# A transformer block: heads in batches of three units, and the maximum rows sent by SyncE in place of GpSimd

## The chip, the cores and the metric

The kernel runs on one core of a Trainium2 chip, in one launch. The metric is the device time of one execution in microseconds (us). The engines are TensorE (PE, matmuls; PEld is its weight load), VectorE (DVE), ScalarE (ACT), GpSimd (POOL) and SyncE (SP, which here does nothing but issue DMAs).

## The reference, cut to what matters

A block of an encoder over 77 context tokens and a decoder over 2 x 2048 tokens, 512 wide, 16 heads of 32. The part that matters here is the decoder's causal self-attention:

```python
yn = _ln(y, dec_n1_s, dec_n1_b)
y = y + _mha(yn, yn, dec_sa_in_w, ..., sb)      # B=2, T=2048, H=16, head size 32
# in _mha, for each of 2 x 16 heads:
scores = q @ k.T / sqrt(32) + bias              # bias: relative position, and -inf above the diagonal
attn = softmax(scores, axis=-1)
out = attn @ v
```

Projections (q, k, v), the output projection, cross attention and a feed-forward layer stand before and behind it. All is float32.

## The kernel before

Four stages follow each other: the projections with the encoder beside them, self-attention, output projection with cross attention, and the feed-forward layer. The change touches self-attention alone (`self_attention`).

**Steps.** There are 8 pairs of heads and 2 sequences, so N = 16 steps. In a step the two heads of a pair are worked on together. The queries are cut into four groups of 512 (g = 0 to 3), the keys into 16 blocks of 128.

**Units.** `SELF_ORDER` gives for each group the units in order, one letter each. F is a key block wholly below the diagonal, B one beside it (biased), D, P and J hold the blocks on the diagonal. A unit has a tile for each head (J one tile for both). For each tile TensorE computes scores into one of NST = 3 PSUM tiles `sa_st` (L1314, "scores"), VectorE adds a bias if the tile is near the diagonal (L1426, L1429), ScalarE takes the exponential into `sa_pr` (L1362), and TensorE multiplies it with the values into `sa_ov` (L1328, "values"). At a group's end ScalarE copies `sa_ov` to `sa_osb` (L1369) and SyncE stores it (L1178, `store`).

**Maxima.** The exponential needs the row maximum of the scores. It comes from a second set of products, "maximum products" (L1301), into NMB = 4 PSUM tiles `sa_mp`; VectorE reduces each (L1408 or L1411). For each group TensorE then transposes the maxima (L1297, a "turn"), VectorE negates them (L1402) into `sa_neg`, and two small DMAs put them as an extra row into the queries, `sa_q` (L1260 on GpSimd; for the first step L1185 on SyncE). These two DMAs are called "the row" of a group below. Scores of group g wait for it. There are 84 maximum products and turns a step, and they run ahead: from a certain batch of step n on they belong to step n + 1.

**Order of work.** It is written out by hand in tables. `BATCHES` cuts the units into batches. For each batch j TensorE first issues the scores of batch j + 1, with maximum products between them (how many ahead of each score is in `MAX_BEFORE[j]`; `REDUCED_BEFORE[j]` says the same for VectorE's reductions and biases), and then the values of batch j. There are 16 batches of mostly two units in a step; the maximum products of the next step begin at batch `MAX_FROM` = 6. The first step has tables of its own (`OPENING_...`). Engines run in step by semaphores; each engine's own order is fixed, so an instruction that waits holds all behind it.

**Loads.** SyncE loads what step n + 1 needs during step n (`load`, L1160 to L1170): two bias tables, then 12 DMAs of 256 KB for q and k (L1038), then v. The first six of these twelve are the half of the tokens that the step's first maximum product waits for (`landed(pe, n, "in", 6)`, L1287). In the steady steps `load(n + 1)` stands behind `store(n, 0)`, the store of group 0.

**Last step.** In it SyncE also has the softmax sums' inverses computed by VectorE (L1450, placed after batch `INVERSE_AT` = 1), stores them (L1199), waits for that, and loads them (L1065) for the stage that follows; GpSimd then works on them.

Of the kernel before, what the change touches and what calls it, by code (L numbers as in the profile page):

```python
# [39 lines left out]
GW = 512  # L40
# [97 lines left out]
def raw(ap):  # L138

    return ap.bitcast(F32)  # L140
# [244 lines left out]
def project(k, io, dr, ident, w, split, pair):  # L385
# [4 lines left out]
    with k:  # L390
# [359 lines left out]
        def _(dve):  # L750
# [130 lines left out]
            for i in range(NG):  # L881
# [4 lines left out]
                for m in range(NM):  # L886
# [23 lines left out]
                    for a in FIRST_AT.get(p, ()):  # L910
# [13 lines left out]
MAX_BEFORE = ((1, 0, 0, 4, 0), (1, 1, 0, 3, 0), (0, 1, 1, 2, 2, 0), (1, 3, 0, 1, 1), (2, 1, 1, 1, 1), (0, 0, 0, 1),  # L924
              (0, 2, 1, 1, 0), (0, 2, 1, 1, 1, 1, 0), (2, 0, 0, 3, 1), (0, 0, 4, 0), (1, 2, 0, 2, 1),
              (0, 1, 1, 2, 0), (1, 2, 1, 2, 1), (2, 0, 0, 3, 1), (1, 1, 0, 2, 2, 0, 1), (0, 0, 3, 0, 1, 1))
REDUCED_BEFORE = ((4, 0, 1), (2, 2, 1), (0, 1, 3, 2), (3, 1, 2), (6,), (0, 0, 0, 1), (3, 0, 1), (6,), (5, 0, 1),
                  (0, 4), (6,), (1, 3, 0), (7,), (4, 0, 2), (7,), (0, 0, 1, 0, 1, 3))
OPENING_MAX_BEFORE = ((3, 2, 1, 2, 2), (1, 0, 5, 2, 0), (3, 0, 1, 4, 1, 0), (1, 2, 2, 0, 2), (2, 0, 2, 0, 5),
                      (0, 0, 1, 3), (0, 0, 0, 1, 2), (1, 2, 2, 1, 1, 0, 1), (0, 1, 1, 3, 1), (1, 0, 0, 3),  # L930
                      (0, 1, 3, 0, 1), (1, 1, 1, 1, 0), (4, 3, 0, 0, 1), (2, 1, 1, 2, 0), (2, 2, 1, 0, 2, 1, 0),
                      (0, 0, 4, 0, 0, 0))
OPENING_REDUCED_BEFORE = ((6, 0, 4), (8, 0, 0), (3, 0, 3, 3), (3, 3, 1), (9,), (0, 0, 1, 3), (0, 0, 3), (8,),
                          (2, 0, 4), (1, 3), (5,), (4, 0, 0), (8,), (5, 1, 0), (8,), (0, 0, 1, 3, 0, 0))
# [144 lines left out]
def self_attention(k, name, dr, ident, weights, early, first, pair):  # L1079
# [43 lines left out]
    def is_first(n):  # L1123
        return isinstance(n.n, int) and n.n == 0
# [4 lines left out]
    with k:  # L1129
# [24 lines left out]
        def _(sp):  # L1154
# [33 lines left out]
            load(Step(0, 0, UNROLL), ahead=True)  # L1188
            row(Step(0, 0, UNROLL), 1)
# [18 lines left out]
            def slot(n, left):  # L1208
                if left == 0:
                    load_sums()  # L1210
                if is_first(n):
                    store(n, 0)
                    row(n, 2)
                    if left >= 1:
                        load(n + 1)
                    row(n, 3)
                    store(n, 1)
                    store(n, 2)
                    store(n, 3)
                else:  # L1220
                    store(n, 0)
                    if left == 0:
                        store_inverses()
                    if left >= 1:
                        load(n + 1)
                    store(n, 1)
                    if left == 0:
                        load_second()
                    store(n, 2)
                    store(n, 3)  # L1230
# [6 lines left out]
        def _(pool):  # L1237
# [17 lines left out]

            def row(n, g):
                pool.wait_ge(s["red"], NX * n + turns[g] + 2)
                pool.sem_inc(s["held"], 1)
                for h in range(2):
                    pool.dma_start(raw(qs[n.par][ROW[h]:ROW[h] + 1, h, g * GW:(g + 1) * GW]),  # L1260
                                   raw(neg[h * TT:(h + 1) * TT, g])).then_inc(s[f"row{g}"], 16)

            def slot(n, left):
                for g in range(GB):
                    if left >= 1:
                        row(n + 1, g)
            run(pool, N, slot, UNROLL)
# [13 lines left out]
        def _(pe):  # L1281
# [22 lines left out]
            def scores(n, i):  # L1304
                u, tile = tiles[i]
                g = units[u].group
                if u in opens:
                    if is_first(n):
                        pe.wait_ge(s["row"], 32 * g + 32)
                    else:  # L1310
# [73 lines left out]
        def _(dve):  # L1384
# [4 lines left out]
            def reduce(n, x):  # L1389
# [6 lines left out]
                if x in turns:  # L1396
                    g = turns.index(x)
                    if isinstance(n.n, int) and n.n == 1:
                        dve.wait_ge(s["row"], 32 * g + 32)
                    else:  # L1400
                        waits(dve, s[f"row{g}"], 32 * n - 32)
# [925 lines left out]
```

## Time and profile before

| | |
|---|---|
| median of 3 runs | 2708.72 us (2706.96 to 2712.02) |
| the profiled execution | 2708.72 us, its span 2706.8 us |
| TensorE busy | 2625.5 us (97% of the span) |
| VectorE busy | 1582.7 us (58%) |
| ScalarE busy | 1248.3 us (46%) |
| GpSimd busy | 477.1 us (18%) |

The span is the time from the first to the last instruction; 1.9 us of the execution lie outside of it. The page of the profile cuts the span into 40 slices of 68 us and gives the busy share of each engine in tenths:

```profile
PE   7999989999999999999999799899999999999998
DVE  5554358888888888888886376567633222222211
ACT  2323114555555555555555355788723322333231
PEclk9999989999999999999999899899999999999999
```

Self-attention is the long even part from slice 6 to 21. One slice is by chance about as long as one of its steps. PEclk is the clock that TensorE was granted, in tenths of the full 2.4 GHz. A busy share counts an engine as busy while an instruction is in flight; for TensorE, whose matmuls overlap, a share near 100% says that it was never empty, not that nothing can be taken out.

### The profile page before, as it was taken

Reading aid. Unit: us, or ns where it says so; the run is one execution under the profiler, and the core shown is the slowest. Engines: PE = TensorE matmul, PEld = TensorE weight load, DVE = VectorE, ACT = ScalarE, POOL = GpSimd, SP = SyncE. Lnnn points to the kernel's source line nnn. Section 1 sums busy time; section 2 is a strip of 40 time slices with the busy share of each in tenths; the row PEclk is TensorE's granted clock in tenths of the full one; section 3 lists DMA queues with packets and bytes.
Section 4 is the critical chain, followed back from the end, with each engine's and each line's share of the span. In section 5 each row is a group of like instructions: output and inputs, shape, how many; then the busy total and the mean of one; then the engine's idle time right before and its main releaser. Section 6 shows DMA issues by size and latency. Waiting matters only on the chain. (4 is left out here: it accounts for less than half of the span.)

```text
span 2706.8 us, 39657 instructions
## 1 busy us (share of the span) xinstructions
PE 2625.5 (97%) x12704; PEld 1806.2 (67%) x12704; DVE 1582.7 (58%) x3635; ACT 1248.3 (46%) x2464; POOL 477.1 (18%) x617
## 2 busy tenths in 40 slices
PE   7999989999999999999999799899999999999998
PEld 6788865555555555555554488677778888888886
DVE  5554358888888888888886376567633222222211
ACT  2323114555555555555555355788723322333231
POOL 5000013000000000000002322387563000000000
PEclk9999989999999999999999899899999999999999
DMA  7656664333333333333332596655331000000000
GB/s 231 218 189 201 201 179 100 73 73 73 74 74 74 74 74 74 74 74 74 73 73 66 149 258 210 215 175 169 128 106 47 5 27 31 31 12 19 31 16 16
DMA packets 146172, 274.99 MB, mean 102 GB/s; under 512 B 28021, under 2 KB 63349, under 8 KB 140730
## 3 DMA queue, kind: packets, MB, share of 16 engines
q1 hardware_dynamic: 136922, 256.99, 33.1%
q0 software_dynamic: 9056, 15.59, 2.0%
q8 instruction: 100, 1.64, 0.2%
q14 instruction: 94, 0.77, 0.1%
HBM read 178.11 MB, written 99.98 MB: 103 GB/s over the span
## 5 line engine op out<-in xcount | busy, mean ns | idle before, releaser
L1362 ACT ACTIVATE sa_pr<-sa_st 128x512 f32<-128x512 f32 x1088 | 593.0, 598 | 435.6 <-DVE sa_st L1429 231.0
L1328 PE MATMUL sa_ov<-sa_pr,sa_v 128*33 128x512 f32 (+3 forms) x2560 | 518.8, 535 | 0.0
L1411 DVE TENSOR_REDUCE sa_part<-sa_mp 128x1 f32<-128x512 f32 x760 | 416.6, 585 | 63.0 <-PE sa_mp L1301 62.2
L1314 PE MATMUL sa_st<-sa_q,sa_k 97*128 97x512 f32 (+3 forms) x1280 | 417.6, 385 | 6.9 <-ACT sa_pr L1362 6.1
L1301 PE MATMUL sa_mp<-sa_k,sa_q 96*128 96x512 f32 (+1 forms) x1256 | 407.4, 383 | 7.9 <-PEq L1285 5.3
L1408 DVE CUSTOM_DVE_ANT_0 sa_mp<-sa_mp,sa_ub 128x512 f32<-128x512 f32 (+1 forms) x496 | 313.3, 660 | 66.4 <-PE sa_mp L1301 60.0
L150 PE MATMUL ff_f<-sa_q,ff_w 128*128 128x512 f32 x1024 | 337.4, 391 | 2.9 <-PEq L2134 2.9
L2129 PE MATMUL ff_o<-ff_w,ca_q 128*128 128x512 f32 x1280 | 330.0, 392 | 3.7 <-DVE ca_q L2180 3.7
L1301 PEld LDWEIGHTS sa_mp<-sa_k,sa_q 96*128 96x128 f32 x1256 | 231.8, 192 | 136.5 <-DVE sa_part L1411 51.4
L2180 DVE TENSOR_TENSOR ca_q<-ca_v,ca_q 128x512 fp32r<-128x512 f32 x128 | 98.8, 772 | 380.6 <-ACT ca_q L2164 380.6
L1314 PEld LDWEIGHTS sa_st<-sa_q,sa_k 97*128 97x128 f32 x1280 | 231.6, 191 | 132.7 <-ACT sa_pr L1362 67.7
L1328 PEld LDWEIGHTS sa_ov<-sa_pr,sa_v 128*33 128x33 f32 x2560 | 127.9, 110 | 277.2 <-issue 214.1
L2129 PEld LDWEIGHTS ff_o<-ff_w,ca_q 128*128 128x128 f32 x1280 | 238.2, 188 | 55.1 <-DVE ca_q L2180 3.7
L2161 ACT ACTIVATE ca_v<-ff_f,ff_b 128x512 f32<-128x512 f32 x128 | 87.8, 686 | 384.0 <-PE ff_f L150 384.0
L1260 POOL DMA_DIRECT2D sa_q<-sa_neg x120 | 59.7, 502 | 976.2 <-DVE sa_neg L1402 963.7
L150 PEld LDWEIGHTS ff_f<-sa_q,ff_w 128*128 128x128 f32 x1024 | 192.9, 188 | 43.6 <-PEq L2134 3.3
L150 PE MATMUL ff_f<-sa_k,ff_w 128*128 128x512 f32 x512 | 199.9, 390 | 0.0
L1429 DVE TENSOR_TENSOR sa_st<-sa_st,sa_tb 128x256 f32<-128x256 f32 (+2 forms) x352 | 146.8, 444 | 41.3 <-PE sa_st L1314 41.3
L1673 ACT ACTIVATE ca_pq<-ca_s,ca_ng 128x77 f32<-128x77 f32 x512 | 117.5, 342 | 22.7 <-DVE ca_ng L1733 22.6
L150 PEld LDWEIGHTS ff_f<-sa_k,ff_w 128*128 128x128 f32 x512 | 96.6, 189 | 20.1
L150 PE MATMUL qkv_ring<-sa_k,qkv_w 128*128 128x512 f32 x384 | 97.3, 404 | 4.0 <-DVE sa_q L893 2.9
L1575 POOL TENSOR_TENSOR ca_pq<-ca_pq,ca_inv 128x308 f32<-128x308 f32 x128 | 86.7, 698 | 56.6 <-DVE ca_inv L1743 56.6
(242 smaller groups left out, 3337.5 us busy)
## 6 DMA issues: line engine op xcount, KB each, us to landing
sa_q<-scratch_q SPq DMA_DIRECT2D x96, 256.0 KB, 7.7
sa_k<-scratch_k SPq DMA_DIRECT2D x96, 256.0 KB, 8.9
scratch_q<-sao_qst SPq DMA_DIRECT2D x32, 512.0 KB, 5.6
ca_q<-scratch_q SPq DMA_DIRECT2D x32, 512.0 KB, 4.3
scratch_q<-sa_q SPq DMA_DIRECT2D x28, 512.0 KB, 8.4
scratch_k<-sa_q SPq DMA_DIRECT2D x28, 512.0 KB, 5.7
sa_v<-scratch_v SPq DMA_DIRECT2D x16, 528.0 KB, 13.3
scratch_o<-sa_osb SPq DMA_DIRECT2D x128, 66.0 KB
```

The source lines that it names most:

```text
L150: last = pe.matmul(out, s, m, start=(k == 0), stop=(k == n - 1))
L1301: pe.matmul(mp[x % NMB][:, 0:w], qs[n.par][rows, h, qb * P:(qb + 1) * P], ks[n.par][rows, h, k0:k0 + w], start=True, stop=True).then_inc(s ...
L1314: last = pe.matmul(st[i % NST][:, at:at + GW - c0], ks[n.par][:, h, kb * P:(kb + 1) * P], qs[n.par][:, h, g * GW + c0:(g + 1) * GW], start ...
L1328: last = pe.matmul(ov[64 * h:64 * h + VW, c0:GW], vs[n.par][:, kb, h, :], pr[:, u % SLOTS, slot, at:at + GW - c0], start=(u in opens), sto ...
L1362: act.activation(pr[:, u % SLOTS, tiles_of[u].index(i), 0:width(i)], st[i % NST][:, 0:width(i)], ACT.Exp, scale=SCALE).then_inc(s["exp"], 1)
L1408: dve.tensor_tensor_reduce(tile, tile, ub[n.par][:, h, GW - w:GW], 1.0, NEG, ALU.add, ALU.max, to)\
L1411: dve.tensor_reduce(to, tile, AX_X, ALU.max).then_inc(s["red"], 1)
L1429: dve.tensor_tensor(tile, tile, tb[n.par][:, h, t.table:t.table + t.biased], ALU.add).then_inc(s["bias"], 1)
L1673: last = act.activation(pq_rows[r][:, j, :], sps[n % 3][:, j * S:(j + 1) * S], ACT.Exp, bias=ng[:, r, j:j + 1])
L2129: last = pe.matmul(ops[i][:], a[:, f % 2, t], b[f], start=(f == 0 and n == 0), stop=(f == FC - 1 and n == 2))
L2161: act.activation(hf[:, f % 2, :], fps[f % 2][:], ACT.Relu, bias=b1[:, f:f + 1]).then_inc(s["relu"], 1)
L2180: dve.tensor_tensor(hl[:, f % 2, :], hf[:, f % 2, :], raw(hh[:, f % 2, :]), ALU.subtract)\
```

## The change

It has three parts. (1) Other tables: the units of a group stand in another order, batches mostly have three units (13 in a step, not 16), the next step's maximum products begin at batch 4 (`MAX_FROM`), and all four tables of counts are new. (2) The rows are issued by SyncE in all steps, between its loads and stores, and no longer by GpSimd. (3) The semaphores follow: one count for each group's row for all steps.

```diff
-SELF_ORDER = ('DPJ', 'FPFDBJF', 'FDFFBJFPFFF', 'FPJFFFFDFFFBFFF')
-BATCHES = ((3,), (2, 2, 3), (2, 2, 2, 2, 3), (2, 2, 2, 2, 2, 2, 3))
+SELF_ORDER = ('DPJ', 'FFPFDJB', 'FFFFFBFJPFD', 'FFFFFJFFBFFDFFP')
+BATCHES = ((3,), (3, 2, 2), (3, 3, 3, 2), (3, 3, 3, 3, 3))
 SLOTS = 6
-MAX_FROM = 6
-OPENING_MAX = 36
-MAX_BEFORE = ((1, 0, 0, 4, 0), (1, 1, 0, 3, 0), (0, 1, 1, 2, 2, 0), (1, 3, 0, 1, 1), (2, 1, 1, 1, 1), (0, 0, 0, 1),
...
+MAX_FROM = 4
+OPENING_MAX = 35
+MAX_BEFORE = ((1, 0, 3, 1, 1, 1, 0), (1, 2, 0, 2, 1), (0, 0, 3, 1), (0, 1, 1, 0, 0, 0, 1), (2, 1, 2, 0, 2, 1, 1),
...
             def row(n, g):
-                sp.wait_ge(s["row"], 32 * g)
-                sp.wait_ge(s["red"], turns[g] + 2)
+                sp.wait_ge(s["red"], NX * n + turns[g] + 2)
                 for h in range(2):
                     sp.dma_start(raw(qs[n.par][ROW[h]:ROW[h] + 1, h, g * GW:(g + 1) * GW]),
-                                 raw(neg[h * TT:(h + 1) * TT, g])).then_inc(s["row"], 16)
+                                 raw(neg[h * TT:(h + 1) * TT, g])).then_inc(s[f"row{g}"], 16)
...
                 if is_first(n):
+                    if left >= 1:
+                        load(n + 1)
+                    row(n, 2)
+                    row(n, 3)
+                    if left >= 1:
+                        row(n + 1, 0)
                     store(n, 0)
...
+                else:
+                    store(n, 0)
+                    if left == 0:
+                        store_inverses()
                     row(n, 2)
                     if left >= 1:
                         load(n + 1)
                     row(n, 3)
                     store(n, 1)
...
                     store(n, 2)
+                    if left >= 1:
+                        row(n + 1, 0)
+                    if left >= 1:
+                        row(n + 1, 1)
                     store(n, 3)
...
-            def row(n, g):
-                pool.wait_ge(s["red"], NX * n + turns[g] + 2)
...
-            def slot(n, left):
-                for g in range(GB):
-                    if left >= 1:
-                        row(n + 1, g)
-            run(pool, N, slot, UNROLL)
-
...
                 if u in opens:
-                    if is_first(n):
-                        pe.wait_ge(s["row"], 32 * g + 32)
-                    else:
-                        pe.wait_ge(s[f"row{g}"], 32 * n)
+                    pe.wait_ge(s[f"row{g}"], 32 * n + 32)
```

SyncE, where a steady step begins, before the change: the last store of the step before (`scratch_o<-sa_osb`), then the store of group 0, then the load (`sa_ub`, `sa_tb` are the bias tables, `sa_q`, `sa_k` the first of the twelve).

```order
L1178 DMA scratch_o<-sa_osb 33x512 [waits sa_out]
L1178 DMA scratch_o<-sa_osb 33x512
L1178 DMA scratch_o<-sa_osb 33x512 [waits sa_out]
L1178 DMA scratch_o<-sa_osb 33x512
L1160 DMA sa_ub<-scratch_sa_U 128x2x256 [waits sa_av]
L1161 DMA sa_tb<-scratch_sa_T 128x2x256
L1162 DMA sa_tb<-scratch_sa_T 128x2x128
L1038 DMA sa_q<-scratch_q 32x2x1024
```

The same place after the change (L1184 is the row):

```order
L1178 DMA scratch_o<-sa_osb 33x512 [waits sa_out]
L1178 DMA scratch_o<-sa_osb 33x512
L1178 DMA scratch_o<-sa_osb 33x512 [waits sa_out]
L1178 DMA scratch_o<-sa_osb 33x512
L1184 DMA sa_q<-sa_neg 1x4x128 [waits sa_red]
L1184 DMA sa_q<-sa_neg 1x4x128
L1160 DMA sa_ub<-scratch_sa_U 128x2x256 [waits sa_av]
L1161 DMA sa_tb<-scratch_sa_T 128x2x256
L1162 DMA sa_tb<-scratch_sa_T 128x2x128
L1038 DMA sa_q<-scratch_q 32x2x1024
```

The two DMAs of group 2's row have come between the store of group 0 and the load.

TensorE, where the first maximum product of the next step stands, before the change (values, a score, then the wait for the first six loads, `sa_in1`). It is in batch 6 of 16:

```order
L1328 MATMUL sa_ov<-sa_pr,sa_v 33x512 [waits sa_exp]
L1328 MATMUL sa_ov<-sa_pr,sa_v 33x512
L158 REGISTER_ALU
L1314 MATMUL sa_st<-sa_q,sa_k 128x512 [waits sa_exp]
L1234 ISA
L158 REGISTER_ALU [waits sa_in1]
L1301 MATMUL sa_mp<-sa_k,sa_q 128x128 [waits sa_red]
```

And after the change (L1299 is the turn, L1327 values, L1303 the maximum product), in batch 4 of 13:

```order
L1299 MATMUL sa_mp<-ident,sa_rmax 8x128 [waits sa_max]
L1327 MATMUL sa_ov<-sa_pr,sa_v 33x256 [waits sa_exp]
L1327 MATMUL sa_ov<-sa_pr,sa_v 33x256
L1327 MATMUL sa_ov<-sa_pr,sa_v 33x512 [waits sa_exp]
L1327 MATMUL sa_ov<-sa_pr,sa_v 33x512
L1249 ISA
L158 REGISTER_ALU [waits sa_in1]
L1303 MATMUL sa_mp<-sa_k,sa_q 128x128 [waits sa_red]
```

What follows the wait, scores among them, is held with it on TensorE. Between the values of group 0's end and this wait there stood the batches 1 to 5 and one score before; there stand the batches 1 to 3 now.

## Rows read from the trace of the kernel before

**Rows 1.** Busy time of each engine in a stretch of 70 us of self-attention.

```profile
core 0: us, PE busy (x) PEld busy (x) DVE busy (x) ACT busy (x) POOL busy (x), PEclk, DMA share, GB/s
820.00:890.00 70.00, 70.00 (x333) 36.43 (x331) 58.60 (x151) 40.03 (x74) 3.98 (x8) 1.00 0.30 71
```

**Rows 2.** Timeline of SyncE: start us, us, engine, line, operation, out<-in. First DMA of two loads.

```profile
491.54 0.40 SPq L1160 DMA_DIRECT2D sa_ub<-scratch_sa_U  x1
...
1377.41 0.40 SPq L1160 DMA_DIRECT2D sa_ub<-scratch_sa_U  x1
```

**Rows 3.** Timeline of TensorE around the values of a batch of two units and of three.

```profile
823.06 2.77 PE L1328 MATMUL sa_ov<-sa_pr,sa_v 128*33 128x512 f32 x12
825.76 0.50 PE L1301 MATMUL sa_mp<-sa_k,sa_q 96*128 96x512 f32 x1
...
881.05 0.34 PE L1301 MATMUL sa_mp<-sa_k,sa_q 96*128 96x384 f32 x1
881.31 1.91 PE L1328 MATMUL sa_ov<-sa_pr,sa_v 128*33 128x512 f32 x8
883.15 0.44 PE L1301 MATMUL sa_mp<-sa_k,sa_q 96*128 96x384 f32 x1
883.43 0.40 PE L1314 MATMUL sa_st<-sa_q,sa_k 97*128 97x512 f32 x1
883.67 0.40 PE L1301 MATMUL sa_mp<-sa_k,sa_q 96*128 96x512 f32 x1
```

**Rows 4.** Timeline of TensorE: behind group 0's values, and the next step's first maximum product.

```profile
898.30 0.50 PE L1301 MATMUL sa_mp<-sa_k,sa_q 96*128 96x512 f32 x1
...
919.20 0.34 PE L1301 MATMUL sa_mp<-sa_k,sa_q 96*128 96x128 f32 x2
```

**Rows 5.** Timeline of ScalarE: the copy of group 0, and three exponentials together.

```profile
898.49 0.60 ACT L1369 ACTIVATE sa_osb<-sa_ov 128x512 f32<-128x512 f32 x1 [0.43 <-PE sa_ov L1328]
...
1002.78 1.57 ACT L1362 ACTIVATE sa_pr<-sa_st 128x512 f32<-128x512 f32 x3 [0.48 <-DVE sa_st L1426]
```

**Rows 6.** Timeline of SyncE: a row, a slow load, and a usual one behind its store.

```profile
422.49 1.21 SPq L1185 DMA_DIRECT2D sa_q<-sa_neg  x2
...
764.37 0.42 SPq L1160 DMA_DIRECT2D sa_ub<-scratch_sa_U  x1
...
769.53 0.38 SPq L1038 DMA_DIRECT2D sa_k<-scratch_k  x1
...
899.25 0.77 SPq L1178 DMA_DIRECT2D scratch_o<-sa_osb  x2
900.28 0.42 SPq L1160 DMA_DIRECT2D sa_ub<-scratch_sa_U  x1
...
904.27 0.38 SPq L1038 DMA_DIRECT2D sa_k<-scratch_k  x1
```

**Rows 7.** DMA issues, us to landing, of the loads issued at 769.53 and 904.27.

```profile
sa_k<-scratch_k SPq DMA_DIRECT2D x1, 256.0 KB, 8.7
...
sa_k<-scratch_k SPq DMA_DIRECT2D x1, 256.0 KB, 8.1
```

**Rows 8.** Timeline of TensorE behind three of its gaps; in brackets the gap.

```profile
965.42 0.55 PE L1314 MATMUL sa_st<-sa_q,sa_k 97*128 97x128 f32 x2 [1.22 <-ACT sa_pr L1362]
...
1718.40 0.83 PE L1606 MATMUL ca_s<-ca_k,ca_q 128*128 128x308 f32 x4 [2.54 <-PEq L73]
...
1978.02 0.50 PE L150 MATMUL ff_f<-sa_q,ff_w 128*128 128x512 f32 x1 [2.92 <-PEq L2134]
```

**Rows 9.** Stretches as in rows 1, behind such gaps; the clock is the third number from the end.

```profile
1719.10:1732.70 13.60, 11.59 (x41) 9.32 (x41) 9.79 (x25) 9.68 (x39) 4.66 (x7) 0.50 0.76 238
1978.50:1981.90 3.40, 3.40 (x10) 2.61 (x9) 0.00 (x0) 0.00 (x0) 1.85 (x4) 0.50 1.01 311
```

**Rows 10.** Timeline of TensorE where the last step begins.

```profile
1439.54 0.50 PE L1301 MATMUL sa_mp<-sa_k,sa_q 96*128 96x512 f32 x1
```

**Rows 11.** Timeline of SyncE in the last step: the inverses' store and their loads.

```profile
1450.15 0.58 SPq L1199 DMA_DIRECT2D scratch_inv<-ca_pq  x1
1452.48 1.75 SPq L1065 DMA_DIRECT2D sao_rb<-scratch_inv  x4
```

**Rows 12.** The page's costliest groups: the reductions of maximum products (busy, mean ns, idle before).

```profile
L1411 DVE TENSOR_REDUCE sa_part<-sa_mp 128x1 f32<-128x512 f32 x760 | 416.6, 585 | 63.0 <-PE sa_mp L1301 62.2
```

More of the change, by code:

```diff
@@ L927 @@
[L927 to L932, printed above, removed]
@@ L933 @@
-OPENING_REDUCED_BEFORE = ((6, 0, 4), (8, 0, 0), (3, 0, 3, 3), (3, 3, 1), (9,), (0, 0, 1, 3), (0, 0, 3), (8,),
-                          (2, 0, 4), (1, 3), (5,), (4, 0, 0), (8,), (5, 1, 0), (8,), (0, 0, 1, 3, 0, 0))
+MAX_FROM = 4
+OPENING_MAX = 35
+MAX_BEFORE = ((1, 0, 3, 1, 1, 1, 0), (1, 2, 0, 2, 1), (0, 0, 3, 1), (0, 1, 1, 0, 0, 0, 1), (2, 1, 2, 0, 2, 1, 1),
+              (2, 2, 0, 2, 1, 1), (1, 1, 1, 2, 0), (1, 1, 0, 3, 1, 1, 0), (2, 3, 1, 0, 2, 0), (2, 1, 1, 0, 2, 1, 1),
+              (1, 2, 0, 1, 1, 2, 0), (1, 1, 1, 3, 0, 1, 1), (0, 0, 0, 3, 1, 0))
@@ new lines @@
+REDUCED_BEFORE = ((6, 0, 1), (3, 0, 3), (0, 1, 0, 3), (3,), (9, 0, 0), (7, 0, 0, 1), (5, 0, 0), (7,), (8, 0),
+                  (5, 3, 0), (5, 0, 2), (6, 0, 2), (0, 0, 0, 1, 0, 3))
+OPENING_MAX_BEFORE = ((0, 4, 0, 0, 3, 1, 2), (2, 0, 2, 0, 3), (3, 0, 4, 0), (4, 0, 2, 1, 1, 4, 0),
+                      (4, 2, 3, 0, 2, 0, 1), (5, 1, 1, 1, 0, 1), (3, 0, 1, 1, 4), (2, 2, 1, 1, 0, 2, 1),
+                      (2, 0, 2, 0, 2, 4), (2, 1, 1, 0, 3, 0, 1), (2, 0, 1, 1, 2, 0, 2), (0, 1, 1, 2, 1, 1, 0),
+                      (0, 0, 0, 3, 2, 1))
@@ L935 @@
+OPENING_REDUCED_BEFORE = ((9, 0, 1), (5, 0, 2), (4, 0, 3, 0), (12,), (10, 2, 0), (9, 0, 0, 0), (8, 0, 1), (9,),
+                          (9, 1), (7, 0, 1), (5, 0, 3), (6, 0, 0), (0, 0, 4, 0, 0, 2))
 INVERSE_AT = 1
@@ L1181, in row @@
             def row(n, g):
-                sp.wait_ge(s["row"], 32 * g)
-                sp.wait_ge(s["red"], turns[g] + 2)
+                sp.wait_ge(s["red"], NX * n + turns[g] + 2)
                 for h in range(2):
                     sp.dma_start(raw(qs[n.par][ROW[h]:ROW[h] + 1, h, g * GW:(g + 1) * GW]),
-                                 raw(neg[h * TT:(h + 1) * TT, g])).then_inc(s["row"], 16)
+                                 raw(neg[h * TT:(h + 1) * TT, g])).then_inc(s[f"row{g}"], 16)
             load(Step(0, 0, UNROLL), ahead=True)
+            sp.wait_ge(s["row"], 32)
+            sp.sem_inc(s["row0"], 32)
             row(Step(0, 0, UNROLL), 1)
@@ L1211, in slot @@
                 if is_first(n):
-                    store(n, 0)
+                    if left >= 1:
[4 more added lines that the diff above has]
+                        row(n + 1, 0)
+                    store(n, 0)
+                    if left == 0:
+                        store_inverses()
+                    store(n, 1)
+                    if left == 0:
+                        load_second()
+                    store(n, 2)
+                    if left >= 1:
+                        row(n + 1, 1)
+                    store(n, 3)
+                else:
+                    store(n, 0)
+                    if left == 0:
+                        store_inverses()
                     row(n, 2)
@@ L1217, in slot @@
                     store(n, 1)
-                    store(n, 2)
-                    store(n, 3)
-                else:
-                    store(n, 0)
-                    if left == 0:
-                        store_inverses()
-                    if left >= 1:
-                        load(n + 1)
-                    store(n, 1)
                     if left == 0:
@@ L1229, in slot @@
                     store(n, 2)
+                    if left >= 1:
+                        row(n + 1, 0)
+                    if left >= 1:
+                        row(n + 1, 1)
                     store(n, 3)
@@ L1254, in _ @@
             pool.wait_ge(s["early"], 16 * (2 * HC + B))
-            def row(n, g):
-                pool.wait_ge(s["red"], NX * n + turns[g] + 2)
[L1258 to L1261, printed above, removed]
-            def slot(n, left):
-                for g in range(GB):
-                    if left >= 1:
-                        row(n + 1, g)
-            run(pool, N, slot, UNROLL)
             for g in range(2):
@@ L1397, in reduce @@
                     g = turns.index(x)
[L1398 to L1401, printed above, removed]
+                    waits(dve, s[f"row{g}"], 32 * n)
                     dve.tensor_scalar(neg[:, g], mp[x % NMB][0:2 * TT, 0:P], -1.0, None, ALU.mult).then_inc(s["red"], 1)
```

3 lines of the change are left out of this document (removed).

## The prediction

> **What bounds the kernel now.** I read the page's slices first, then the busy time of stretches inside self-attention. The reader is to see that TensorE is busy for 70.00 of 70 us while VectorE has 58.60 and ScalarE 40.03 [rows 1]: TensorE is never empty, and the other two have room. The first DMA of a load comes once a step, so two of them, 13 steps apart, give a step's length: (1377.41 - 491.54) / 13 = 68.1 us [rows 2]. A step is then what TensorE issues plus its small pauses, and the change can pay in one way: fewer pauses. Next I read TensorE's timeline around a batch's values, for the price of going from one kind of matmul to the other. Last I followed the transfers, since the change moves both the load and the instruction that waits for it.
>
> **What three batches fewer are worth.** The values of three units reach from 823.06 to 825.76, 2.70 us, those of two from 881.31 to 883.15, 1.84 us [rows 3]; a unit is 0.86, and 0.12 is left over for each batch. The last matmul ahead of values takes 0.26 from start to start (881.05 to 881.31), the first behind them 0.28 (883.15 to 883.43), both 384 columns wide. A 512-wide one takes 0.24 (883.43 to 883.67), so 384 columns are 0.18, and entering costs 0.08, leaving 0.10 [rows 3]. A batch thus costs 0.30 us beside its matmuls. The matmuls themselves are the same in number and size; 13 batches in place of 16 save 0.9 us a step. What does the new order ask of the others? Six scores now go through three PSUM tiles in one batch. Exponentials follow each other every 0.49 us ((1.57 - 0.60) / 2, the 0.60 being one alone) [rows 5], so the sixth score can start about 2.1 us after the first. In most batches six to nine maximum products lie between, and the room is 2.7 to 3.0 us. In batch 3 only two do, and I count 0.4 us of waiting. The batch with nine maximum products begins with narrow ones, and VectorE has had little in the batch before; by 0.6 us for a full reduction [rows 12] the fifth to the ninth find a free tile. I count nothing there.
>
> **The load comes later and is wanted earlier.** This is the part that decides. Before: group 0's values end at 898.30 [rows 4], the copy starts at 898.49 [rows 5], the store goes out at 899.25, the load begins at 900.28, its sixth q/k DMA is issued at 904.27 [rows 6] and takes 8.1 us to land [rows 7], at 912.4. The first maximum product of the next step runs at 919.20 [rows 4]. The load is 6.8 us early and costs nothing.
>
> After: from the end of group 0's values it is 0.95 us to the store and 1.03 to where the load began; ahead of it now stand the two DMAs of group 2's row, 1.21 us of issue on this engine [rows 6]. Their own data has long been there. The sixth landing is 12.1 us behind the load's first issue (900.28 to 912.4), in the slow case 13.9 (764.37 to 769.53 + 8.7) [rows 6, 7]. I take 12.6, nearer to the usual one. Sum: 0.95 + 1.03 + 1.21 + 12.6 = 15.8 us behind the end of group 0 (15.3 to 17.1).
>
> TensorE reaches the waiting instruction earlier, since only the batches 1 to 3 lie between. By the order they hold values of 3, 2 and 1.5 units (J counts as half): 6.5 x 0.86 = 5.6 us. Their scores are 4, 3 and 6, their maximum products 4 full and 2 of 384, 4, and 2: as full matmuls 9.5 + 7 + 8 = 24.5, at 0.24 us [rows 3] 5.9. Three batches at 0.30 are 0.9, the wait of above 0.4. That makes 12.8, with a turn 12.9 us. So TensorE waits 15.8 - 12.9 = 2.9 us in each step that has a load behind a group 0: steps 1 to 14. The first step issues its load at once and has none; the last has no load. The bounds: 2.4 by the usual load and 4.2 by the slow one; if TensorE's own waits are a microsecond more than I count, 1.4. Everything on TensorE is queued behind it, the scores too, so VectorE and ScalarE can't use the time. A step becomes 68.1 - 0.9 + 2.9 = 70.1 us.
>
> **What the clock makes of the gap.** In this kernel TensorE has gaps of 2.54 and 2.92 us, and behind them it was granted half of its clock, 1.2 GHz, for 13.6 and 3.4 us; a gap of 1.22 us [rows 8] stands within self-attention, where the stretch of rows 1 and those like it show the full clock. The gap that I forecast is of the first size. A stretch of 3.4 us at half clock costs a TensorE that is full 1.7 us; 13.6 us would cost 6.8 [rows 9]. I take 3.4 us, and in three steps of four: 1.3 us a step, with 0 and 1.7 as the near bounds.
> The Trainium skill, "TensorE: Matmul & The Clock Gate" (section "What's actually happening"), says that the throttled state is the default and that activity releases it, so that idling brings it back. By that rule the gap would be paid for a second time, as rows 8 and 9 show for gaps of its size; without it the sum below would be 18 us less.
>
> **The other edits.** GpSimd loses 120 small DMAs. It waits nearly all the time here (3.98 us busy of 70) [rows 1]; nothing is gained. The rows of the groups 0, 1 and 3 go out well ahead of their scores: group 3's is queued behind the load, but its scores come some 15 us after it. Ends of the stage: ten of the maximum products go from the last step to the first, as the next step's begin earlier. On TensorE that is 10 x 0.234 = 2.3 us one way and the other; in the first step VectorE has 10 x 0.6 us more [rows 12] and comes near its limit, which I put at 2.5 us (0 to 6). In the last step group 2's row now stands behind the inverses' store, the wait for it and their loads. That store was issued 10.6 us into the step (1439.54 to 1450.15) [rows 10, 11]; batch 1's reductions end about 1 us later now, so 11.7. Then 2.3 to the loads and 1.75 for them [rows 11], 1.2 for the row: 17.0. Its landing behind these loads lies between 2 us (next to nothing in the queue) and the 8.1 of a full one [rows 7]; I take 4.5, so 21.5. The scores of group 2 are due at 14.3 by the same count as above: batch 0 has 12 full matmuls and 2.5 units, 2.9 + 2.2 + 0.3 = 5.4, batch 1 5.2 and batch 2 3.7. TensorE waits 7 us (5 to 11), then has a half clock, 1.7, and 0.9 are saved. The ends together: 2.5 - 0.9 in the first step, 7 + 1.7 - 0.9 in the last, +9.4.
>
> **The sum**, against the profiled execution, 2708.7 us, which is also the median shown: 14 x (-0.9 + 2.9 + 1.3) = 46.2, and 9.4 for the ends: +55.6, **2764 us**.
>
> **The rivals.**
> - *The wait is there and the clock stays* (as behind the gap of 1.22 us). 14 x 2.0 = 28, ends 7.7: 2744 us. For it: both half clocks in rows 9 stand where little had run just before on the other engines too. Against: the size of the gap.
> - *The load is in time, and the batches pay.* It would take 2.9 us in one step, by a TensorE that comes later than my count or DMAs that land sooner with no other traffic. Then 16 x 0.9 = 14 are saved, less up to 7 in the last step: 2694 to 2702 us, faster. It decides where the sixth landing is within 12.9 + 0.9 us of group 0's end, the gap being then paid by the saving; today's fastest usual chain without the row, 14.1 us (898.30 to 912.4), is already past the 12.9.
> - *Half clock for more than 3.4 us* a time, as the 13.6 in rows 9: 6.8 us in each step would cost 3.4, so 14 x (2.0 + 3.4) + 12 = 88: 2796 us.
> - *No change*: gap and saving cancel, a wait of 0.9 us.
>
> **How the numbers follow.** Forecast 0.55, clock stays 0.16, longer half clocks 0.14, load in time 0.11, cancel 0.04. Differences over 0.2% (5 us) can be told from none. Slower 0.86, same 0.03, faster 0.11. The range leaves out the two cases below and reaches to the bounds of the wait without a clock and to the long half clocks: 2724 to 2797 us.
>
> **What would show it.** In the changed kernel: a step of 70 to 72.5 us by the first DMA of successive loads; one gap of 2 to 4 us on TensorE in each of 14 steps, ahead of the 128-wide maximum product, released by the DMA into `sa_q` or `sa_k`; the granted clock below 1.00 in the stretches of self-attention; a gap of 5 us or more in the last step ahead of a score, released by the row. I am wrong if TensorE shows no gap ahead of that product, or if the step is under 68 us.

## The result and the profile after

The changed kernel takes **2773.75 us** (median of 4 runs, 2771.76 to 2774.79), the kernel before 2709.73 us in the runs beside it (2706.96 to 2712.02). The ratio is 1.0235, with an interval of 1.0218 to 1.0253: it is slower by 64 us. The forecast was 2764 us, in a range of 2724 to 2797. The mechanism that it described is the one that happened, but three of its terms were off by about 10 us or more, in both directions.

The profiled execution took 2773.57 us, with a span of 2771.5 (before: 2706.8). The page, busy time of each engine, and TensorE's slices and clock:

```profile
PE 2654.5 (96%) x12704; PEld 1820.8 (66%) x12704; DVE 1567.9 (57%) x3635; ACT 1243.3 (45%) x2464; POOL 418.7 (15%) x497
...
PE   7999989999999999999999899999999999999998
...
PEclk9999989999999999999999999999999999999999
```

In the slices the gaps can't be seen. The slice is 69 us, and a gap is 2 to 4 us. It has to be read from the steps. The timeline of SyncE, first DMA of two loads (it answers rows 2):

```profile
496.27 0.45 SPq L1160 DMA_DIRECT2D sa_ub<-scratch_sa_U  x1
...
1445.53 0.45 SPq L1160 DMA_DIRECT2D sa_ub<-scratch_sa_U  x1
```

(1445.53 - 496.27) / 13 = 73.0 us a step; before it was 68.1. The chain of one step, from the same view, from those of TensorE and ScalarE, and from the view of the DMA issues (us from issue to landing; answering rows 4 to 7):

```profile
788.13 0.50 PE L1303 MATMUL sa_mp<-sa_k,sa_q 96*128 96x512 f32 x1
...
788.33 0.60 ACT L1368 ACTIVATE sa_osb<-sa_ov 128x512 f32<-128x512 f32 x1 [0.28 <-PE sa_ov L1327]
...
789.09 0.77 SPq L1178 DMA_DIRECT2D scratch_o<-sa_osb  x2
789.96 1.24 SPq L1184 DMA_DIRECT2D sa_q<-sa_neg  x2
791.47 0.44 SPq L1160 DMA_DIRECT2D sa_ub<-scratch_sa_U  x1
...
795.50 0.38 SPq L1038 DMA_DIRECT2D sa_k<-scratch_k  x1
...
sa_k<-scratch_k SPq DMA_DIRECT2D x1, 256.0 KB, 8.3
...
799.64 1.48 PE L1327 MATMUL sa_ov<-sa_pr,sa_v 128*33 128x256 f32 x8
803.90 0.47 PE L1303 MATMUL sa_mp<-sa_k,sa_q 96*128 96x128 f32 x1 [2.77 <-DMA sa_k<-scratch_k]
```

Group 0's values end at 788.13. The load begins 3.3 us later, its sixth q/k DMA is issued at 795.50 and lands 8.3 us behind, at 803.8. TensorE ended the last values at 801.1 and stands for 2.77 us. The waits of the 14 steps with such a load, 488.2 to 1509.2 (engine, what waited <- what it waited for: us in total, times, longest):

```profile
PE sa_mp L1303 <- DMA sa_k<-scratch_k: 38.0, 14, 4.0
```

One gap a step, 2.71 us on average, 2.14 to 3.96. Three stretches of that kernel, columns as in rows 1: behind the gap of 2.77 us, the rest of the same step, and all 14 steps:

```profile
803.20:810.00 6.80, 6.10 (x17) 4.50 (x19) 4.48 (x18) 2.28 (x4) 0.00 (x0) 0.50 1.04 218
810.10:868.00 57.90, 57.88 (x283) 30.18 (x280) 47.49 (x120) 31.62 (x59) 0.00 (x0) 1.00 0.09 27
488.20:1509.20 1021.00, 979.83 (x4538) 509.41 (x4537) 788.17 (x2045) 547.38 (x1008) 0.00 (x0) 0.97 0.29 68
```

The clock (third number from the end) is at half, 1.2 GHz, for 6.8 us behind the gap and then full again. In the kernel before the 14 steps are one stretch at the full clock:

```profile
485.70:1439.60 953.90, 951.54 (x4537) 492.55 (x4537) 798.99 (x2044) 552.07 (x1009) 54.59 (x110) 1.00 0.31 73
```

Where the 64.7 us of the span are (stretches between the ends of a step's last values):

| part | before | after | difference |
|---|---|---|---|
| up to the end of the first step | 485.7 | 488.2 | +2.5 |
| steps 1 to 14 | 953.9 | 1021.0 | +67.1 |
| the last step | 61.9 | 70.1 | +8.2 |
| TensorE's pause behind the last values | 14.4 | 2.3 | -12.1 |
| sum | | | +65.7 |

The missing -1.0 us lies in the stages behind. The +67.1 of the 14 steps is made of 38.0 us of gaps, of some 28 us for the half clock, and of 0.5 us by which another pause in step 8 grew (before 0.51 and 1.22 us, after 2.23): together 66.5 or more. The half clock is 63.2 us outside the gaps, and at half clock 0.43 us pass from one 512-wide matmul's start to the next, in place of 0.24; so (0.43 - 0.24) / 0.43 of the time is lost, 28 us, and 32 if TensorE's pauses doubled too. The 12.6 us that three batches fewer were to save in these steps should stand against that, and they don't: with 28 us for the clock nothing is left of them, with 32 about 3 us. **The saving is missing.**

In the last step (answering rows 11 for SyncE, and TensorE's score behind it):

```profile
1520.94 0.60 SPq L1200 DMA_DIRECT2D scratch_inv<-ca_pq  x1
1523.29 1.75 SPq L1065 DMA_DIRECT2D sao_rb<-scratch_inv  x4
1525.09 1.28 SPq L1184 DMA_DIRECT2D sa_q<-sa_neg  x2
...
1530.68 0.80 PE L1313 MATMUL sa_st<-sa_q,sa_k 97*128 97x512 f32 x1 [7.23 <-DMA sa_q<-sa_neg]
```

The row goes out behind the store of the inverses and their loads. The score that waits for it starts 4.3 us behind the end of its issue, and TensorE stands for 7.23 us.

### The profile page after: what moved, and what is told of

It is laid out like the page before. It is cut to its first block and busy times, and to the rows that moved or that the text cites. A ratio compares the mean times of both kernels' runs of the same rounds, so it can differ in the third digit from the quotient of the medians.

```text
span 2771.5 us, 39589 instructions
## 1 busy us (share of the span) xinstructions
PE 2654.5 (96%) x12704; PEld 1820.8 (66%) x12704; DVE 1567.9 (57%) x3635; ACT 1243.3 (45%) x2464; POOL 418.7 (15%) x497
## 3 DMA queue, kind: packets, MB, share of 16 engines
q8 instruction: 101, 1.65, 0.3%
## 5 line engine op out<-in xcount | busy, mean ns | idle before, releaser
L1327 PE MATMUL sa_ov<-sa_pr,sa_v 128*33 128x512 f32 (+3 forms) x2560 | 516.5, 540 | 0.0
L1303 PE MATMUL sa_mp<-sa_k,sa_q 96*128 96x512 f32 (+1 forms) x1256 | 431.5, 397 | 47.2 <-DMA sa_k<-scratch_k 38.0
L1407 DVE TENSOR_REDUCE sa_part<-sa_mp 128x1 f32<-128x512 f32 x760 | 412.0, 583 | 62.0 <-PE sa_mp L1303 61.9
L1313 PE MATMUL sa_st<-sa_q,sa_k 97*128 97x512 f32 (+3 forms) x1280 | 434.5, 398 | 12.4 <-DMA sa_q<-sa_neg 7.2
L1303 PEld LDWEIGHTS sa_mp<-sa_k,sa_q 96*128 96x128 f32 x1256 | 243.6, 199 | 184.4 <-issue 77.0
L1327 PEld LDWEIGHTS sa_ov<-sa_pr,sa_v 128*33 128x33 f32 x2560 | 133.3, 112 | 300.3 <-issue 238.6
L1313 PEld LDWEIGHTS sa_st<-sa_q,sa_k 97*128 97x128 f32 x1280 | 240.3, 197 | 109.4 <-ACT sa_pr L1361 44.1
L1276 POOL TENSOR_TENSOR sao_ot<-sao_ot,sao_rb 128x512 f32<-128x512 f32 x8 | 10.2, 1270 | 1101.5 <-DMA sao_rb<-scratch_inv 1101.5
L1425 DVE TENSOR_TENSOR sa_st<-sa_st,sa_tb 128x256 f32<-128x256 f32 (+2 forms) x352 | 141.1, 441 | 43.6 <-PE sa_st L1313 43.4
```

Source lines behind the costliest of these rows:

```text
L1303: pe.matmul(mp[x % NMB][:, 0:w], qs[n.par][rows, h, qb * P:(qb + 1) * P], ks[n.par][rows, h, k0:k0 + w], start=True, stop=True).then_inc(s ...
L1327: last = pe.matmul(ov[64 * h:64 * h + VW, c0:GW], vs[n.par][:, kb, h, :], pr[:, u % SLOTS, slot, at:at + GW - c0], start=(u in opens), sto ...
L1407: dve.tensor_reduce(to, tile, AX_X, ALU.max).then_inc(s["red"], 1)
L1425: dve.tensor_tensor(tile, tile, tb[n.par][:, h, t.table:t.table + t.biased], ALU.add).then_inc(s["bias"], 1)
```

## The experiments

All ratios are against the kernel before, in the same runs. Step lengths, gaps and half clocks of each are read from its timeline and stretches as above. The edits are against the changed kernel unless it is said otherwise.

**The load ahead of the store.** Tables and queues stay as changed; group 2's row and the load behind it move ahead of the store, so that they no longer wait for group 0's copy.

```
 else:
+    if left >= 1:
+        row(n, 2)
+        load(n + 1)
     store(n, 0)
     if left == 0:
         store_inverses()
-    row(n, 2)
-    if left >= 1:
-        load(n + 1)
+        row(n, 2)
     row(n, 3)
```

> The changed kernel, with one edit in SyncE's order: in the steps 1 to 14 group 2's row and then the load stand ahead of the store of group 0, and no longer behind it. Theory (the load of the next step lands too late, and the gap lowers the clock): in the changed kernel a step took 72.9 us, of which 2.75 us on average were the gap ahead of the first maximum product and about 2.2 us the half clock behind it. Both go: steps of 68.1 to 68.3 us, no stretch at half clock within the steps 1 to 14, 14 x 4.7 = 66 us less, 2707 us. Rival A (the three batches saved are worth 0.9 us a step once the gap is away, as the prediction had it): steps of 67.2 us, 2694 us. Rival B (the gap is not the load's place but something else that the first maximum product waits for): gaps stay over 1 us, over 2745 us.

Measured: 2711.01 us (2706.94 to 2715.34, 10 runs), ratio 1.0002, 0.9992 to 1.0012. TensorE runs from the values into the next step's product with no gap in front of it, and the 14 steps are at the full clock but for step 8 (6.8 us at half):

```profile
779.05 1.49 PE L1328 MATMUL sa_ov<-sa_pr,sa_v 128*33 128x256 f32 x8
780.47 0.44 PE L1304 MATMUL sa_mp<-sa_k,sa_q 96*128 96x128 f32 x2
...
490.00:1447.00 957.00, 953.60 (x4530) 491.97 (x4532) 784.65 (x2045) 545.64 (x1008) 0.00 (x0) 1.00 0.31 73
```

The theory's 2707 us is 4 us off (step 8 takes 73.5 us, against 69.87 in the kernel before), its cause holds; the two rivals fall. Nearly all of the slowdown is the late load and what it brings. But the steps are 67.8 to 68.2 us long (step 12: 68.5), as before, and not 67.2: a kernel with the new batches, the full clock and no gap isn't faster a step. The last step still has its gap (7.39 us); what gives that back is read in the next pair.

**The two halves of the change.** First the kernel before with the new tables, rows and loads where they were; then the changed queues with the old tables.

```
--- kernel before                --- changed kernel
-SELF_ORDER ... (16 batches)     -SELF_ORDER ... (13 batches)
+SELF_ORDER ... (13 batches)     +SELF_ORDER ... (16 batches)
 slot(), row(): unchanged         slot(), row(): unchanged
```

> The kernel before with the changed tables alone (orders, batches of three, maximum products from batch 4 on); rows are on GpSimd and SyncE's order is the old one. Theory: the load then starts 1.2 us earlier against the changed kernel, as no row stands ahead of it; the gap ahead of the first maximum product falls from 2.75 to about 1.5 us. Gaps of 1.2 us were followed by no half clock so far, gaps of 2.4 and more mostly were: steps of 69.7 us and few or no half clocks, 14 x 1.6 = 22 us over before; the last step has no wait for the row of group 2; the pause of 14.4 us at the stage's end stays. About 2728 us. Rival C (a gap of 1.5 us also brings the half clock): 71.5 us a step, 2752 us. Rival D (the clock falls by something else than the gap, the tables alone do not bring a gap): steps of 68.1, 2708 us.

> The changed kernel with the tables of the kernel before: batches of two, maximum products from batch 6 on; rows and loads in SyncE's new order. Theory: the first maximum product stands 7 us later in the step, the load 1.2 us later; no gap in the steps 1 to 14, steps of 68.1 us. The last step has the gap of some 7 us for group 2's row with its half clock, 9 to 12 us. At the stage's end GpSimd's drain took 11.2 us before and 2.9 us in the changed kernel; if it is the row DMAs of GpSimd that make it long, the pause behind the last values is 2.3 us and not 14.4, 12 us less. Together 2706 to 2710 us. Rival E (the drain is long for another reason, such as GpSimd's late products in the last step alone): the pause stays over 10 us, 2718 to 2722 us.

Measured, tables alone: 2741.23 us (2735.52 to 2742.73, 4 runs), ratio 1.0106, 1.0089 to 1.0124. Its waits for the load, its 14 steps, and two of its gaps on TensorE:

```profile
PE sa_mp L1301 <- DMA sa_k<-scratch_k: 21.0, 14, 2.5
...
488.80:1478.00 989.20, 965.10 (x4532) 498.20 (x4532) 785.64 (x2044) 546.07 (x1008) 55.58 (x112) 0.98 0.30 71
...
718.78 0.44 PE L1301 MATMUL sa_mp<-sa_k,sa_q 96*128 96x128 f32 x2 [2.00 <-DMA sa_k<-scratch_k]
...
1286.07 0.44 PE L1301 MATMUL sa_mp<-sa_k,sa_q 96*128 96x128 f32 x2 [1.00 <-DMA sa_k<-scratch_k]
```

The gap is 1.5 us on average, 1.2 less than with the row's two DMAs ahead of the load, which took 1.21 us of issue [rows 6]. So the row's place and the order of the batches add up, and the order alone, which makes TensorE arrive early, carries more than half of the gap. Half clock stands in 6 of the 14 steps (30.6 us in all); in one of them, step 8 (10.2 us), it begins at another pause, of 2.23 us, and not at the load's. It doesn't go by the gap's size alone: behind the gap of 1.00 us stood 3.4 us at half clock, behind those of 2.00, 1.77 and 1.65 us none. The time fell between the theory and rival C, since half clocks came in some steps and not in the others; rival D falls.

Measured, queues alone: 2705.04 us (2702.55 to 2710.93, 10 runs), ratio 0.9984, 0.9974 to 0.9993. With the old tables TensorE comes to the load late enough, and the 1.2 us don't matter. Its last step has gaps of 1.21 and 5.31 us and is 70.75 us long, 8.8 more than before, and yet the kernel isn't slower; rival E (2718 to 2722) falls. What gives it back stands at the end of the stage. TensorE's first matmul of the next stage, in the kernel before, with tables alone, with queues alone, and in the changed kernel:

```profile
1515.97 1.62 PE L150 MATMUL sa_ops<-sa_wo,sa_k 128*128 128x512 f32 x3 [14.44 <-DVEq L2000]
...
1550.17 2.04 PE L150 MATMUL sa_ops<-sa_wo,sa_k 128*128 128x512 f32 x4 [10.88 <-DVEq L2000]
...
1515.92 1.39 PE L150 MATMUL sa_ops<-sa_wo,sa_k 128*128 128x512 f32 x5 [2.34 <-DVEq L1996]
...
1581.67 1.19 PE L150 MATMUL sa_ops<-sa_wo,sa_k 128*128 128x512 f32 x2 [2.33 <-DVEq L1996]
```

A drain is an instruction that every engine has at the end of a stage (L73). GpSimd's drains (duration in ns, shortest, median, longest), in the kernel before, tables alone, queues alone, changed:

```profile
L73 POOLq DRAIN  x5: 3209/5573/11183, 340.7 to 2548.1; - x5
...
L73 POOLq DRAIN  x5: 3201/6033/11195, 341.4 to 2581.9; - x5
...
L73 POOLq DRAIN  x5: 2875/4931/7976, 342.3 to 2545.6; - x5
...
L73 POOLq DRAIN  x5: 2865/4932/7969, 340.3 to 2612.7; - x5
```

The longest drain, 11.2 us, is there where GpSimd issues the rows, and gone where it doesn't; there the drain at this place takes 2.9 us. So the pause of TensorE goes with the rows' queue; the tables alone leave 10.88 us of it.

That this drain is on the path can be read from three runs: TensorE's first matmul starts 0.77 us behind its end in the kernel before (drain 1504.02 to 1515.20), 0.74 with the tables alone and 0.73 with both places early (below). The queue moves the drain's start too. GpSimd multiplies outputs with the inverses in the last step, and where it sends the rows, group 3's row stands ahead of these products (the kernel before, then a version below, "the same queues with the old tables"):

```profile
1465.89 1.00 POOL L1260 DMA_DIRECT2D sa_q<-sa_neg  x2 [24.71 <-DVE sa_neg L1402]
1466.90 1.29 POOL L1274 TENSOR_TENSOR sao_ot<-sao_ot,sao_rb 128x512 f32<-128x512 f32 x1
...
1462.11 1.28 POOL L1276 TENSOR_TENSOR sao_ot<-sao_ot,sao_rb 128x512 f32<-128x512 f32 x1 [1018.63 <-DMA sao_rb<-scratch_inv]
```

That is 27.3 us into the last step in the one (from 1439.6) and 20.7 in the other (from 1441.4). So the drain begins 2.5 us behind the last values in the kernel before and 4.0 ahead of them in the other. Their last steps are equally long (61.93 and 61.95 us), and the pause is 14.44 and 2.34: this is the clean pair for the 12.1 us, of which 8.3 are the drain's own difference and the rest its earlier start (an estimate). Why the drain is longer there, no run shows. In the changed kernel the two ends of the stage aren't independent: its drain begins at 1568.7, 10.6 us ahead of the last values, also because the last step is 8.2 us longer. Even a drain of 11.2 us would have ended only 0.6 us behind them, in place of 13.7 before (an estimate from these figures).

**Both places early.** The load ahead of the store, and the last step's row ahead of the inverses.

```
 else:
-    store(n, 0)
-    if left == 0:
-        store_inverses()
     row(n, 2)
     if left >= 1:
         load(n + 1)
+    store(n, 0)
+    if left == 0:
+        store_inverses()
     row(n, 3)
```

> The changed kernel with the edit of e1_load_early and also, in the last step, the row of group 2 issued ahead of the store of group 0 and of the inverses. Theory: against e1_load_early the gap of 7.2 us in the last step and its half clock of 10.2 us go, 7.2 + 5.1 = 12 us: 2695 us, faster than the kernel before by 14 us. Rival F (the last step then waits for the exponentials instead, as its other batches do for 0.28 us each): only the gap goes, 7 us: 2700 us.

Measured: 2701.23 us (2699.98 to 2702.14, 5 runs), ratio 0.9966, 0.9952 to 0.998. The last step is 60.31 us in place of 69.7, so its gap was worth 9.4 us with its half clock (9.8 between the two medians). The expected 2695 was missed, and the rival's 2700 was hit, but not for its reason: TensorE has no gap over 0.3 us in this last step. The 12 us were too many because, with the load alone moved, the 10.2 us at half clock begin at 1464.4, within the gap (1461.96 to 1469.35), so that TensorE works in only some 5 of them. The steps are again 67.8 to 68.2 us (step 12: 68.5, step 8: 73.3), so the fewer batches bring nothing here either.

**The same queues with the old tables.** The edit is that of the version above, and the tables are those of the kernel before.

> e5_both with the tables of the kernel before: batches of two, SyncE sends the rows, group 2's row and the load stand ahead of the store of group 0 in every step from the second on, the last one too. Theory: new queues without the new tables. e4_queues_only lost a gap of 5.3 us and a half clock of 10.2 us in its last step; both go: 2705 - 5.3 - 5.1 = 2695 us, at least as fast as e5_both (2701), since batches of three gain nothing in the steady steps (68.0 us in both) and cost 2.4 us in the first. Rival (batches of three are worth something in the first or last step): slower than e5_both.

Measured: 2699.33 us (2696.8 to 2702.07, 5 runs), ratio 0.9959, 0.9945 to 0.9973. The expected 2695 was missed by 4 us. The last step is 8.8 us shorter than with the queues alone, and not the 10.4 expected, as that half clock too had begun within the gap (at 1459.8; the gap ends at 1463.08); the rest is within the spread of the runs. Its steps are 67.85 to 68.07 us (step 2: 68.4, step 8: 70.5). Sixteen batches and thirteen cost the same. This is the best version found that computes the reference, by less than its runs differ from those of the one above.

**Matmuls in the gap.** Eight extra matmuls, 1.9 us, on data of the step before, stand between TensorE's arrival and its wait for the load. Their results are overwritten.

```
 if x == 0:
+    waits(pe, s["red"], NX * n + x - NMB + 2)
+    for _ in range(8):
+        pe.matmul(mp[x % NMB][:], qs[1 - n.par][0:3 * HD, 0, 0:P],
+                  ks[1 - n.par][0:3 * HD, 0, 0:GW], start=True, stop=True)
     landed(pe, n, "in", 6)
```

> The changed kernel, with 8 matmuls more ahead of the wait for the load in each step: 512 columns each, into the PSUM tile that the first maximum product then overwrites; they serve nothing but to keep TensorE at work for 1.9 us of the gap. Theory (the half clock comes from the gap): the gap falls from 2.75 to about 0.9 us, the half clocks behind it go in most steps; 14 x 2.2 = 31 us less in spite of more work, 2 us more in the first step, which has no gap: about 2745 us. Rival (the clock falls by something else, such as the load's traffic or the order of work): half clocks stay, about 2775 us.

Measured: 2755.02 us (2750.93 to 2763.25, 4 runs), ratio 1.0157, 1.0142 to 1.0173: 19 us faster than the changed kernel, for more work; 10 above the theory, 20 below the rival. One of its gaps, and its waits:

```profile
797.41 2.12 PE L1294 MATMUL sa_mp<-sa_k,sa_q 96*128 96x512 f32 x8
800.24 0.44 PE L1307 MATMUL sa_mp<-sa_k,sa_q 96*128 96x128 f32 x2 [0.71 <-DMA sa_k<-scratch_k]
...
PE sa_mp L1307 <- DMA sa_k<-scratch_k: 11.7, 13, 1.7
```

The load's landing hardly moved: 11.7 us of gaps and 14 x 1.9 of extra matmuls are 38.3, against the 38.0 of the changed kernel. What moved is the clock: half clocks in 5 of 14 steps, 27.3 us, in place of 63.2. By 0.44 of the difference that is worth 15.8 us, and the 14 steps of the profiled execution, itself the longest of its four runs, are 13.4 us shorter. So the half clock is a cost beside the wait, brought by TensorE standing idle and not by the transfer.

**What eats the saving.** The version with both places early, with plain reductions that read half of each tile (the maxima aren't the right ones), so that VectorE frees the PSUM tiles sooner.

```
-    dve.tensor_reduce(to, tile, AX_X, ALU.max).then_inc(s["red"], 1)
+    dve.tensor_reduce(to, tile[:, 0:w // 2], AX_X, ALU.max).then_inc(s["red"], 1)
```

> e5_both, with VectorE's plain reductions (not those that add the mask) over the first half of their columns alone, so the maxima are not the right ones; TensorE's and ScalarE's work is as it was. It asks whose waits ate the saving of the batches: within a step TensorE's pauses between matmuls that are not at the border of a batch are 2.6 us in e5_both and 1.4 in the kernel before. Theory (about half of the new 1.2 us are waits for VectorE's reductions, the rest waits for exponentials in batch 3): steps of 67.4 us in place of 68.0, 14 x 0.6 plus 2 us in the first step, 2690 us. Rival G (all are waits for exponentials, the other engines' load does not matter): steps of 68.0, 2700 us. Rival H (all are VectorE's): steps of 66.8 us, 2682 us.

Measured: 2690.21 us (2688.72 to 2694.8, 4 runs), ratio 0.9929, 0.9914 to 0.9944. Its plain reductions take 368 ns in place of 583, as asked for:

```profile
L1407 DVE TENSOR_REDUCE sa_part<-sa_mp 128x1 f32<-128x256 f32 x760 | 256.9, 368 | 125.6 <-PE sa_mp L1303 122.7
```

But its steps are 67.6 to 67.9 us (step 12: 68.3): only some 0.24 us shorter, where the theory wanted 0.6 and rival H 1.2. So VectorE takes a fifth of the 1.2 us. The theory's 2690 us was hit by luck. Of the 12 us between the two profiled executions only 3 are in these steps: step 8 had no half clock in this kernel (69.7 in place of 73.3 us), the first step was 1.4 us shorter, and 3.1 us lie ahead of the first maximum product (393.84 in place of 396.97), where nothing was changed.

**q and k ahead of the tables of the load.** The load stays behind store and row, but its first six q/k DMAs, here `half_load(0)`, go out before the three of `sa_ub` and `sa_tb`; `half_load(1)` are the other six. (`ahead` is true only for the load of the first step's own data, which stays as it was.)

```
+    if not ahead:
+        half_load(0)
     sp.dma_start(ub[to][:, :, 2 * P:GW], ...)
     sp.dma_start(tb[to][:, :, P:3 * P], ...)
     sp.dma_start(tb[to][:, :, 0:P], ...)
     if not ahead:
+        half_load(1)
```

> The changed kernel with another order inside the load: the six q/k DMAs that the first maximum product waits for are issued first, then the two bias tables (three DMAs, 640 KB), then the rest. The load as a whole starts where it did. Theory (what sets the gap is the landing of the sixth q/k DMA, with all that is queued ahead of it): three issues of 0.5 us and 640 KB go from its front, so it lands about 3 us earlier; the gap of 2.75 us falls under 0.5 us, though VectorE may now wait up to a microsecond for the table that the first reduction adds. Steps of 68.1 to 69.2 us, half clocks rare, 2707 to 2722 us. Rival (what sets the gap is the start of the load, whatever its order, for instance because its DMAs share the bandwidth and land together): gaps stay over 2 us, over 2750 us.

Measured: 2715.82 us (2711.92 to 2719.45, 10 runs), ratio 1.0021, 1.0011 to 1.0031. Its waits for the load:

```profile
PE sa_mp L1308 <- DMA sa_k<-scratch_k: 3.0, 4, 1.4
```

The sixth q/k DMA lands 9.4 to 10.9 us behind the load's first issue, 9.8 in the mean, where it was 12.6: the theory holds, and its rival (over 2750 us) falls. Moving three DMAs behind six brings back 58 of the 64 us, without touching the order of the matmuls or the place of the row.

## Why the prediction was right, and where it was wrong

**Right: the wait.** The load was to land 15.8 us behind the end of group 0's values; it did so at 15.1 to 16.9, 15.7 in the mean. TensorE was to arrive at 12.9; it came at 12.92 to 12.99. The gap was to be 2.9 us once in each of 14 steps, ahead of the 128-wide product; it was 2.71. The load moved ahead of the store takes the gap away, and so do the old tables; the row's two DMAs are 1.2 us of it, the tables alone leave 1.5, and the six DMAs sent first land 2.8 us earlier. So the start of the load, its landing and TensorE's arrival have each been moved by themselves. The landing, 12.6 us behind the first issue in the mean, lay between the usual load and the slow one of rows 6 and 7, as chosen.

**Wrong: "13 batches in place of 16 save 0.9 us a step".** The two steps with no half clock are 70.34 and 70.41 us long with gaps of 2.14 and 2.16: 68.2 without them, against 68.1 before. Split by where the time passes on TensorE, in step 5 of the kernel before and of the one with both places early, whose step has no gap. The first row and the base of the three below the values are what the matmuls take by their width, 0.235 us for 512 columns; the three are what passes beyond it:

| us in a step | 16 batches | 13 batches |
|---|---|---|
| maximum products, turns and scores | 31.91 | 31.91 |
| values | 31.21 | 30.84 |
| entering values | 1.80 | 1.35 |
| first matmul behind values | 1.56 | 1.15 |
| other pauses between matmuls | 1.36 | 2.58 |
| step | 67.85 | 67.84 |

The price of a border was right, even low: the three borders are worth 0.37 + 0.45 + 0.41 = 1.2 us. What failed is "I count nothing there", and the 0.4 us of waiting in batch 3, which stood in the arrival of TensorE but not in the length of the step. Longer stretches between values ask for more tiles in a row. Batch 3 of that kernel:

```profile
776.28 0.40 PE L1313 MATMUL sa_st<-sa_q,sa_k 97*128 97x512 f32 x1
776.51 0.40 PE L1303 MATMUL sa_mp<-sa_k,sa_q 96*128 96x512 f32 x1
776.75 1.62 PE L1313 MATMUL sa_st<-sa_q,sa_k 97*128 97x512 f32 x4
778.21 0.27 PE L1299 MATMUL sa_mp<-ident,sa_rmax 128*8 128x128 f32 x1
```

The last four scores take 1.46 us from start to start, where four matmuls of that size take 4 x 0.235 = 0.94: this is the wait for ScalarE's exponentials, some 0.5 us. The weight loads of the last three scores wait for `sa_pr` and start 0.49 us apart, as the exponentials do [rows 5]. Halved reductions brought back 0.24 more. The remaining 0.5 of the 1.2 is spread over short pauses ahead of many matmuls, and I can't put it down to one engine by a run.

**Too small: the half clock.** "3.4 us, and in three steps of four" was to cost 1.3 us a step. It came in 12 of 14 steps, so in somewhat more than three of four, but for 5.3 us a time outside the gaps (3.4 six times, 6.8 five times, 10.2 once). That is 2.0 us a step, 2.3 if the pauses doubled too. The size that I took from one row of 3.4 us [rows 9] was the smallest of those that occur; the kernel before had also 6.8 us at half clock beside a gap of 3.12 us, at 1545.49, which I didn't weigh. The cited section of the Trainium skill, "TensorE: Matmul & The Clock Gate", "What's actually happening", has idling bring the throttled state back; the 12 steps and the filled gap agree with it. Two steps do not show it: behind their gaps of 2.14 and 2.16 us the clock stayed full. The rival in which the clock stays (2744 us) falls, and the rival of long half clocks had the right sign and too large a size. The load in time, and the rival in which gap and saving cancel, fall with the gap of 2.71 us.

**Wrong: "nothing is gained" by GpSimd's loss.** In the steps nothing was, but behind the stage TensorE's pause shrank from 14.44 to 2.33 us, which is 12.1 us. I had read GpSimd's busy time only, and its 3.98 us of 70 don't show that its drain at the stage's end, 11.2 us long, stands on the path, nor that the last row holds its products back. In the changed kernel some of the 12.1 us is owed to the longer last step, as said above, so this term and the last step's 8.2 can't be priced apart there.

**The ends** were to cost 9.4 us and cost 10.7: 2.5 in the first step (1.6 forecast) and 8.2 in the last (7.8). The last step's row was there 4.3 us behind the end of its issue, where I took 4.5, and the gap was 7.23 for a forecast of 7. By the tables nine maximum products and turns leave the last step, and not ten (29 before, 20 after), which is worth 0.2 us.

**The sum.** From 46.2 for the 14 steps: +12.6 for the missing saving, -2.6 for the gap, +9.8 for the clock, +0.5 in step 8, which is 66.5; with ends of 10.7 and -12.1 for the pause it is 65.1, for a span that grew by 64.7. The 2764 us were 10 us low; without the 12.1 that I had not counted they would have been 22 low. Three errors of about 10 to 13 us each have hidden one another in part, so the nearness of the total is luck in part, and not a proof of its terms.

**Open.** Step 8 is longer than its neighbours in every kernel (69.87 us before, 73.3 with both places early). It is there that the loop's body (steps 4 to 7, then 8 to 11) repeats for the first time, and ScalarE shows one idle stretch there that no engine's work explains: in the kernel before, among the waits of steps 1 to 14,

```profile
ACT sa_pr L1362 <- issue: 2.4, 1, 2.4
```

That the repeat causes it was only argued. It carries a half clock in some kernels and none in others, which makes 3 us between two versions that else are alike. What decides whether a gap of 1 to 2 us is followed by a half clock stays open as well.

## What to carry to other kernels

When an order is packed more tightly, work out for every transfer when the engine now arrives at the wait, not only when the transfer starts: here 2.7 us of slack too few turned into 4.7 us a step, since a full TensorE pays for a gap a second time in clock. A border that disappears is a saving only if the longer stretch has its tiles ready; count the waits inside it before counting the border. And look at what an idle engine still owes at the end of the stage: its queue can be on the path while its busy share is near nothing.

## What the hardware showed that was not expected

- GpSimd's drain at the end of the stage took 11.2 us after it had issued the stage's row DMAs, and 2.9 us where SyncE issued them; TensorE's pause there was 14.44 and 10.88 us against 2.33 to 2.92.
- Gaps of 1.00 us (tables alone), 1.15 and 1.25 us (filled gap) were followed by 3.4, 6.8 and 3.4 us at half clock, while behind gaps of 2.00 us (tables alone), 2.14 and 2.16 us (changed kernel) the clock stayed full.
- Eight matmuls whose results nobody reads made the kernel 19 us faster, by standing where TensorE would have been idle.
- The order of the DMAs inside a load was worth 58 us: behind three others, the six wanted first had landed 12.0 to 13.6 us after the load's first issue; ahead of those three it was 9.4 to 10.9 us, and they were in time in 10 of 14 steps, and 3.0 us late in the other four together.
